# Audio tower on one core: the feed-forward mixes the values of two examples together every second step, in a loop of 16

### Which function is being tuned?

```python
gate = softmax(relu(x @ Wg1 + bg1) @ Wg2 + bg2)          # x = layernorm(h)
top_w, top_i = top_k(gate, 2); top_w = softmax(top_w)
q, k = split(x @ Wqk + bqk)                              # per expert e: qe, ke of 64 columns
for e in range(3):
    ve  = x @ Wv[e] + bv[e]
    ...                                                  # e == 0: a conv of 3 taps over qe
    att = softmax(causal(qe @ ke.T / 8))                 # 125 x 125
    ys[e] = att @ ve
combined = concat(ys[e] * w_e[e])                        # 125 x 192
h = h + combined @ Wp + bp
```

### What was edited?

- Mixture: at every odd step the products of two examples are issued together, six matmuls into three blocks of 125 columns of one bank; the third expert of the even example goes to partitions 0 to 63 and that of the odd one to partitions 64 to 127. One activation of 128 x 375 copies them out, where two activations per example did. The output products of a pair follow at that step and the next, with the second weight block kept twice, each with zeros in the half that belongs to the other example.
- Tile products of queries and keys: 5, 3, 5, 2 over four steps instead of 4, 4, 4, 3.
- Value bias: the values have a 126th row that holds bv (loaded once by DMA), and the probabilities have a 126th column that holds the row sum, which is scaled and transposed with them. The bias matmul of three bf16 parts remains for the 32 gate columns, and comes last in its group.
- Output bias: GpSimd adds bp to h, one 125 x 192 addition per step.
- The loop is of 16 steps and runs 3 times; the residual addition comes one step later (a skew of 16).

```diff
-ATT_SKEW, FFN_SKEW = 12, 15
+ATT_SKEW, FFN_SKEW = 12, 16
-        f_bparts = sb("f_bparts", [128, DIM + NH], bf16)
-        f_wp = sb("f_wp", [128, 2, DIM])
+        f_bparts = sb("f_bparts", [128, NH], bf16)
+        f_bp = sb("f_bp", [S, DIM])
+        f_wp = sb("f_wp", [128, 3, DIM])
...
-    ramp = -(-FFN_SKEW // 8)
+    ramp = -(-FFN_SKEW // 16)
...
-    with eng.Fori(ramp, BATCH // 8) as i:
-        for j in range(8):
-            mix(i * 8 + j, j, i)
+    with eng.Fori(ramp, BATCH // 16) as i:
+        for j in range(16):
+            mix(i * 16 + j, j, i)
...
-    vv = [sb(f"f_v{i}", [S, DIM]) for i in range(8)]
+    veven, vodd = sb("f_veven", [SP, 8, DIM]), sb("f_vodd", [SP, 4, DIM])
-    prob = [sb(f"f_prob{i}", [S, NE, S]) for i in range(2)]
-    probT = [sb(f"f_probT{i}", [S, NE, S]) for i in range(2)]
-    mixT = [sb(f"f_mixT{i}", [128, 2, S]) for i in range(2)]
+    prob = [sb(f"f_prob{i}", [S, NE, SP]) for i in range(2)]
+    probT = [sb(f"f_probT{i}", [SP, NE, S]) for i in range(2)]
+    mixT = [sb(f"f_mixT{i}", [128, 3, S]) for i in range(2)]
...
-    ZS, ZT, VS, TL, TA, CV, LG, SC, PT, MX, OT, OA = 1, 2, 6, 6, 8, 9, 10, 12, 13, 14, 14, FFN_SKEW
+    ZS, ZT, VS, TL, TA, CV, LG, SC, PT, MX, OT, OA = 1, 2, 6, 6, 8, 9, 10, 12, 13, 14, 15, FFN_SKEW
+    PORTIONS = (0, 5, 8, 13, 15)
...
     def sync(sp):
+        for dst, n in ((veven, 8), (vodd, 4)):
+            src = bv[:, 0:DIM].rearrange("a (b n) -> a b n", b=1).broadcast_to([1, n, DIM])
+            sp.dma_start(dst[S:SP, :, :], src).then_inc(bv_in, 16)
...
             b = t - MX
-            if there(b, BATCH):
+            if (j - MX) % 2 and there(b, BATCH):
...
-                x, y = vv[(j - MX) % 8], probT[(j - MX) % 2]
-                nc.tensor.matmul(B_MIX[0:HD, 0:S], x[:, 0:HD], y[:, 0, :], start=True, stop=True)
-                nc.tensor.matmul(B_MIX[HD:128, 0:S], x[:, HD:128], y[:, 1, :], start=True, stop=True)
-                nc.tensor.matmul(B_MIX[0:HD, S:2 * S], x[:, 128:DIM], y[:, 2, :], start=True, stop=True)\
+                for n, x, y in ((0, even, probT[0]), (1, odd, probT[1])):
+                    nc.tensor.matmul(B_MIX[0:HD, n * S:(n + 1) * S], x[:, 0:HD], y[:, 0, :], start=True, stop=True)
+                    nc.tensor.matmul(B_MIX[HD:128, n * S:(n + 1) * S], x[:, HD:128], y[:, 1, :], start=True, stop=True)
+                nc.tensor.matmul(B_MIX[0:HD, 2 * S:3 * S], even[:, 128:DIM], probT[0][:, 2, :], start=True, stop=True)
+                nc.tensor.matmul(B_MIX[HD:128, 2 * S:3 * S], odd[:, 128:DIM], probT[1][:, 2, :], start=True, stop=True)\
                     .then_inc(p["mix"], 1)
...
-                nc.tensor.matmul(B_V[0:S, 0:DIM + NH], onesb[:, 0:S], f_bparts[:, :], start=True, stop=False)
                 for k, (x, w, r) in enumerate(PASSES):
-                    last = nc.tensor.matmul(B_V[0:S, 0:DIM + NH], zpart(x, u, s)[:, 0:S], w[:, r, 2 * DIM:FW],
-                                            start=False, stop=(k == len(PASSES) - 1))
-                last.then_inc(p["v"], 1)
+                    nc.tensor.matmul(B_V[0:S, 0:DIM + NH], zpart(x, u, s)[:, 0:S], w[:, r, 2 * DIM:FW],
+                                     start=(k == 0), stop=(k == len(PASSES) - 1), skip_group_check=True)
+                nc.tensor.matmul(B_V[0:S, DIM:DIM + NH], onesb[:, 0:S], f_bparts[:, :], start=False, stop=True,
+                                 skip_group_check=True).then_inc(p["v"], 1)
...
-                    last = nc.tensor.transpose(B_PT[0:S, e * S:(e + 1) * S], prob[(j - PT) % 2][:, e, :], ident[0:S, 0:S])
+                    last = nc.tensor.transpose(B_PT[0:SP, e * S:(e + 1) * S], prob[(j - PT) % 2][:, e, :], ident[0:S, 0:S])
...
-                for q in range(4 * s, min(4 * s + 4, 15)):
+                for q in range(*PORTIONS[s:s + 2]):
...
-                for n, k in enumerate((128, HD + 1)):
-                    last = nc.tensor.matmul(B_OUT[0:S, 0:DIM], mixT[(j - OT) % 2][0:k, n, :], f_wp[0:k, n, :],
-                                            start=(n == 0), stop=(n == 1))
-                last.then_inc(p["out"], 1)
+                x = mixT[(j - OT) % 4 // 2]
+                nc.tensor.matmul(B_OUT[0:S, 0:DIM], x[:, odd, :], f_wp[:, 0, :], start=True, stop=False)
+                nc.tensor.matmul(B_OUT[0:S, 0:DIM], x[:, 2, :], f_wp[:, 1 + odd, :], start=False, stop=True).then_inc(p["out"], 1)
...
-                nc.scalar.activation(x[:, 0, :], B_MIX[:, 0:S], ACT.Copy)
-                nc.scalar.activation(x[0:HD, 1, :], B_MIX[0:HD, S:2 * S], ACT.Copy).then_inc(a["mixT"], 1)
+            if (j - MX) % 2 and there(b, BATCH):
+                act.wait_ge(p["mix"], pairs(i, j, MX) + 1)
+                nc.scalar.activation(mixT[(j - MX) % 4 // 2][:, :, :], B_MIX[:, 0:3 * S].rearrange("p (n s) -> p n s", n=3),
+                                     ACT.Copy).then_inc(a["mixT"], 1)
...
-                    last = nc.scalar.activation(prob[u][:, e, :], B_S[0:S, e * S:(e + 1) * S], ACT.Exp, bias=nmax[u][:, e:e + 1],
-                                                accum_out=den[u][:, e:e + 1])
+                    last = nc.scalar.activation(prob[u][:, e, 0:S], B_S[0:S, e * S:(e + 1) * S], ACT.Exp, bias=nmax[u][:, e:e + 1],
+                                                accum_out=prob[u][:, e, S:SP])
...
+            b = t - 2
+            if there(b, BATCH):
+                if not there(t, BATCH):
+                    pool.wait_ge(d["z"], b + 1)
+                nc.gpsimd.tensor_tensor(h_all[:, b, 0:DIM], h_all[:, b, 0:DIM], f_bp[:, :], ALU.add).then_inc(g["resid"], 1)
```

More of the change, by code:

```diff
@@ L110, in audio_tower @@
         f_w = tmp("f_w", [128, 2, FW])
-        f_bvg = tmp("f_bvg", [3, DIM + NH])
+        f_bg = tmp("f_bg", [3, NH])
         y_all = tmp("y_all", [S, BATCH, NY])
@@ L151, in audio_tower @@
             (f_w[64:128, 1, :], ins["f_w"][128:DIM, :]), (f_bqk[:, :], ins["f_bqk"]),
-            (f_bvg[:, :], ins["f_bvg"].broadcast_to([3, DIM + NH])),
+            (f_bg[:, :], ins["f_bvg"][:, DIM:DIM + NH].broadcast_to([3, NH])),
             (f_wp[:, 0, :], ins["f_wp"][0:128, :]), (f_wp[0:HD, 1, :], ins["f_wp"][128:DIM, :]),
-            (f_wp[HD:HD + 1, 1, :], ins["f_bp"]),
+            (f_wp[HD:128, 2, :], ins["f_wp"][128:DIM, :]), (f_bp[:, :], ins["f_bp"].broadcast_to([S, DIM])),
             (f_wg2[:, :, :].rearrange("p e n -> p (e n)"), ins["f_wg2"].broadcast_to([S, NE * (NH + 1)])),
@@ L198, in _ @@
                 att["sync"](sp)
-                pipeline(sp, mix["sync"](sp), BATCH, 8, FFN_SKEW)
+                pipeline(sp, mix["sync"](sp), BATCH, 16, FFN_SKEW)
                 sp.wait_ge(mix["stored"], 16 * BATCH)
@@ L217, in both @@
                     att0(b, b % 4, b // 4)
-                    mix0(t, t % 8, t // 8)
+                    mix0(t, t % 16, t // 16)
                     att1(b, b % 4, b // 4)
-                    mix1(t, t % 8, t // 8)
-                    mix2(t, t % 8, t // 8)
+                    mix1(t, t % 16, t // 16)
+                    mix2(t, t % 16, t // 16)
                 joined(pe, att_step, mix_step, both)
@@ L322, in joined @@
         att(t, t % 4, t // 4)
-    ramp = -(-FFN_SKEW // 8)
+    ramp = -(-FFN_SKEW // 16)
     if before is not None:
         before(start)
-    for t in range(8 * ramp):
+    for t in range(16 * ramp):
         both(start + t, t)
-    with eng.Fori(ramp, BATCH // 8) as i:
-        for j in range(8):
-            mix(i * 8 + j, j, i)
+    with eng.Fori(ramp, BATCH // 16) as i:
+        for j in range(16):
+            mix(i * 16 + j, j, i)
     for t in range(BATCH, BATCH + FFN_SKEW):
-        mix(t, t % 8, t // 8)
+        mix(t, t % 16, t // 16)
 def there(t, items):
@@ L384, in tokens @@
     xg, x_in, frames = v["xg"], v["x_in"], v["frames"]
-    f_w, f_wh, f_wl, f_bvg, f_bparts, less_b = (v[n] for n in ("f_w", "f_wh", "f_wl", "f_bvg", "f_bparts", "less_b"))
+    f_w, f_wh, f_wl, f_bg, f_bparts, less_b = (v[n] for n in ("f_w", "f_wh", "f_wl", "f_bg", "f_bparts", "less_b"))
     f_bqk, f_bqs, f_cb, f_cbs = (v[n] for n in ("f_bqk", "f_bqs", "f_cb", "f_cbs"))
@@ L405, in tokens @@
     yrest = sb("yrest", [S, G, NY])
-    bp0, bp1 = sb("bp0", [3, DIM + NH], bf16), sb("bp1", [3, DIM + NH], bf16)
-    brest, bless = sb("brest", [3, DIM + NH]), sb("bless", [3, DIM + NH])
+    bp0, bp1 = sb("bp0", [3, NH], bf16), sb("bp1", [3, NH], bf16)
+    brest, bless = sb("brest", [3, NH]), sb("bless", [3, NH])
     first_log = sb("first_log", [128, 1])
@@ L638, in mixing @@
                 if t in (15, 16):
-                    part, whole = ((bp0, f_bvg), (bp1, brest))[t - 15]
+                    part, whole = ((bp0, f_bg), (bp1, brest))[t - 15]
                     if t == 15:
@@ L1187, in ffn_tiles @@
     nmax = [sb(f"f_nmax{i}", [S, NE]) for i in range(2)]
-    den = [sb(f"f_den{i}", [S, NE]) for i in range(2)]
     rden = [sb(f"f_rden{i}", [S, NE]) for i in range(2)]
@@ L1221, in ffn @@
```

(66 more changed lines are left out.)

6 lines of the change are left out of this document (3 added, 3 removed).

### What did one profiled run look like?

How to read it: one execution, slowest core, us unless ns; L and a number is a source line. 1 busy time by engine, 2 the same in 40 slices (tenths; PEclk the granted TensorE clock), 3 DMA queues, 4 the chain that set the end, 5 groups by cost and what they waited for, 6 DMA issues and landing times.

```text
span 639.6 us, 18784 instructions
## 1 busy us (share of the span) xinstructions
PE 605.2 (95%) x5389; PEld 486.4 (76%) x5389; DVE 537.0 (84%) x1746; ACT 514.3 (80%) x1645; POOL 319.9 (50%) x553
## 2 busy tenths in 40 slices
PE   5998678999999999999999899999999999999997
PEld 2564335788888888888877688888888888988875
DVE  1689879999999999999987788888888888888663
ACT  2899737999999999999997577887777877887764
POOL 2336765987777777777785233333333233333120
PEclk9999857999999999999999999999999999999999
DMA  4420000000000000000000000000000000000001
GB/s 120 122 73 14 4 2 0 3 3 0 0 0 0 0 0 0 0 0 0 0 3 2 2 8 23 23 24 24 23 19 24 24 24 19 24 24 24 28 24 37
DMA packets 19903, 11.84 MB, mean 19 GB/s; under 512 B 10302, under 2 KB 19576, under 8 KB 19868
## 3 DMA queue, kind: packets, MB, share of 16 engines
q1 hardware_dynamic: 19310, 11.27, 6.5%
q10 hardware_dynamic: 558, 0.14, 0.1%
HBM read 5.15 MB, written 6.14 MB: 18 GB/s over the span
## 4 chain that ended last, share of the span: by engine, by line
PE 73%; DVE 8%; issue 2%; ACT 2%; DVEq 0%; POOL 0%; ACTq 0%; POOLq 0%
PE bank L1341 8%; PE bank L846 7%; PE bank L1293 7%; PE bank L958 6%; PE bank L1354 6%; PE bank L945 6%; PE bank L1317 5%; PE bank L1304 3%; PE bank L854 3%; PE bank L1327 3%; PE bank L1276 2%; PE bank L1315 2%; PE bank L884 2%; PE bank L861 2%; PE bank L1306 2%
## 5 line engine op out<-in xcount | busy, mean ns | idle before, releaser
L1162 POOL TENSOR_TENSOR kl<-kf,kh 125x768 f16<-125x768 f32 x64 | 105.1, 1642 | 9.4 <-POOL kh L1156 1.1
L1561 POOL TENSOR_TENSOR f_rstd<-f_vare,neg_half 125x1 f32<-125x1 f32 x64 | 35.9, 561 | 126.5 <-DVE f_vare L1480 126.3
L974 ACT ACTIVATE kf<-bank,ln 125x384 f32<-125x384 f32 x128 | 74.3, 582 | 10.5 <-PE bank L854 5.5
L979 ACT ACTIVATE qf<-bank,ln 128x375 f32<-128x375 f32 x128 | 73.5, 574 | 1.7 <-PE bank L861 0.3
L1156 POOL CAST kh<-kf 125x768 f16<-125x768 f32 x64 | 52.6, 822 | 41.2 <-ACT kf L974 41.0
L1405 ACT ACTIVATE f_prob<-bank,f_nmax 125x125 f32<-125x125 f32 x192 | 66.8, 357 | 1.8 <-DVE f_nmax L1476 1.3
L1032 DVE TENSOR_REDUCE mxk<-bank 125x6 f32<-125x384 f32 x128 | 65.3, 551 | 2.2 <-PE bank L846 0.8
L1032 DVE TENSOR_REDUCE mx_all<-bank 125x384 f32 (+1 forms) x128 | 67.0, 529 | 0.1
L1069 DVE TENSOR_REDUCE cbd<-bank 64x90 f32<-64x270 f32 x128 | 55.3, 432 | 0.9
L958 PE MATMUL bank<-w_vo,rnT 84*125 84x192 f32 x256 | 52.6, 328 | 1.8 <-ACT rnT L1020 1.8
L1354 PE MATMUL bank<-f_wp,f_mixT 128*125 128x192 f32 (+1 forms) x256 | 52.9, 328 | 0.5 <-ACT f_mixT L1395 0.5
(11 more groups left out here) (228 smaller groups left out, 2103.6 us busy)
## 6 DMA issues: line engine op xcount, KB each, us to landing
out<-h_all SPq DMA_DIRECT2D x64, 93.8 KB
xg<-in_x SPq DMA_DIRECT2D x16, 195.3 KB
f_w<-in_f_w SPq DMA_DIRECT2D x1, 304.0 KB
f_w<-in_f_w SPq DMA_DIRECT2D x2, 152.0 KB
wqk_a<-in_wq SPq DMA_DIRECT2D x1, 144.0 KB
wqk_a<-in_wk SPq DMA_DIRECT2D x1, 144.0 KB
wv_a<-in_wv SPq DMA_DIRECT2D x1, 144.0 KB
projb<-in_projb SPq DMA_DIRECT2D x1, 144.0 KB
```

Source lines behind the costliest of these rows:

```text
L974: nc.scalar.activation(kf[u % 2][:, half * HALF:(half + 1) * HALF], B_X[half][0:S, 0:HALF], ACT.Exp, bias=ln4[0:S, :]).then_inc(a["ek"], 1)
L979: nc.scalar.activation(qf[u % 4][:, 3 * half:3 * half + 3, 0:S], B_X[half][:, 0:3 * S].rearrange("p (n s) -> p n s", n=3), ACT.Exp, bias=l ...
L1162: nc.gpsimd.tensor_tensor(kl[(j - KQ) % 2][0:S, :], kf[(j - KQ) % 2][:, :], kh[(j - KQ) % 2][0:S, :], ALU.subtract).then_inc(g["kl"], 1)
```

### What were the times without the change?

| what | value |
|---|---|
| time, median of 3 runs | 640.94 us (640.8 to 644.36) |
| the profiled execution, its own time | 641.4 us |
| its span | 639.6 us |
| granted TensorE clock, mean | 0.973 |
| PE busy | 605.2 us (95%) |
| DVE busy | 537.0 us (84%) |
| ACT busy | 514.3 us (80%) |
| POOL busy | 319.9 us (50%) |
| chain that ended last | PE 73%, DVE 8%, ACT 2%, issue 2% |

### What was predicted before the run?

The prediction took PE to bound the feed-forward stage (busy 30.00 of 30 us). From 641 us it took 16 for PE's saving and added 4 for VectorE's uneven steps and the drain: 629 us, 8 times in 10 between 620 and 640.

### Faster or slower?

The kernel now needs 0.89% more time.

The changed kernel takes 647.15 us (646.46 to 650.86, 7 runs) against 641.84 us for the kernel before in the same comparison: a ratio of 1.0089, with an interval of 1.0065 to 1.0112. It is slower by 0.9%. The profiled span went from 639.6 to 645.3 us.

A forecast was written before the change was run, and what follows sets the result against it.

The forecast's parts named there:

- the price of the added GpSimd operation: VectorE's uneven steps, beside one more GpSimd addition per step, were to take back perhaps 3 us.
- that slack: VectorE's wait for the output product, 20.9 us in 200, read as about 0.45 us per step.
- the saving on PE: Mixture and bias matmul on PE together: 0.25 us per step less, times 64 examples 16 us.
- the mixture of a pair: On PE, three side-by-side blocks, about 0.85 us instead of 1.16 for two examples: 0.31 per pair or 0.16 per step less.
- The bias matmul: On PE, 32 columns instead of 224: about 0.06 us instead of about 0.15, so 0.09 less per step.
- The rival named in the prediction: Loop of 16 loads code each turn, some microseconds, while VectorE holds the step: about 649 us; slower by over 1%: 0.09.
- The drain: At the kernel's end the later residual step costs about 1 us, the last two examples being mixed together.

### Why was the prediction wrong, and which part of it held?

**The step that failed was the price of the added GpSimd operation.** The prediction forecast 629 us: 16 us saved on PE, and about 3 us taken back by VectorE "beside one more GpSimd addition per step". The kernel took 647.15 us, 5.3 us more than the kernel before it. Without that one addition of 125 x 192 per step, and with all the rest of the change, it took 631.16 us, 10.6 us less than the kernel before. So the addition costs 16.0 us, not a part of 3. The sum had no term for what the addition does on GpSimd, which was busy for only 10.40 us in 30. Two things about it don't show in that busy share.

**First, its place in an engine's list.** GpSimd also makes the gate weights, a chain of small operations that ends in f_keep, and VectorE waits for f_keep once in four steps. The addition stood ahead of its last three operations. With the addition moved behind them in every fourth step, the kernel took 640.21 us, 6.9 us less, and the wait fell from 1.77 to 1.19 us per four steps. The chain was already VectorE's longest GpSimd wait before the change (7.5 us in 200, 0.62 each), and it grew even without the addition (10.0 us in 200, 0.77 each). A shorter step reaches a chain of fixed length sooner; that is the likely reason, but no run tests it.

**Second, what it does to the engine beside it.** While GpSimd adds, VectorE's convolutions take 1069 instead of 725 ns and 808 instead of 527 ns, about 1.0 us per four steps. They fell back to 725 and 527 ns when the addition was left out, and also when it was kept but started earlier in the step, at the end of the row maximum; that kernel took 637.23 us. The Trainium skill, in the page "SBUF — State Buffer", section "Who interferes with whom", states that VectorE and GpSimd share one pair of SBUF ports, that a VectorE instruction with two SBUF inputs contends with a GpSimd instruction that reads SBUF, and that a reduction never contends on this chip. By that rule the traces agree: the convolution steps with two SBUF inputs went from 725 to 1069 ns, f_mixw, also with two, took 0.69 instead of 0.15 us where GpSimd's long product ran beside it, and f_zTh, a subtraction with one input in PSUM and one in SBUF, started while the addition of that last kernel ran and kept its 0.29 us. The row maxima stayed at 512 to 516 ns in every kernel, but no addition overlapped more than 0.31 us of one, so they test the rule little. These rows of the changed kernel, VectorE and GpSimd, show the second case:

```profile
515.52 0.69 DVE L1472 TENSOR_TENSOR f_mixw<-f_rden,f_top 125x3 f32<-125x3 f32 x1
```
```profile
515.23 0.96 POOL L1564 TENSOR_TENSOR f_gprod<-f_hid,f_wg 125x396 f32<-125x396 f32 x1 [0.24 <-ACT f_hid L1428]
```

An operation on three numbers per row ends at 516.21, where the product ends at 516.19. Before the change the product mostly fell into VectorE's idle time, and f_mixw took 151 ns in the mean against 289 now. Without the addition it took 215, so about half of that growth comes from the rest of the change.

VectorE's busy and idle time per four steps, examples 16 to 48, sets the two side by side:

| kernel | four steps, us | VectorE busy | VectorE idle |
|---|---|---|---|
| without the addition | 16.16 | 14.16 | 2.01 |
| addition behind the chain in every fourth step | 16.82 | 15.13 | 1.69 |
| the changed kernel | 17.40 | 15.18 | 2.22 |

From the first row to the second only the operations grew, by 0.97 us, and 0.32 us less idle time took up a part of it. From the second to the third it is nearly all idle time, the longer wait for f_keep. So the 9.0 us that remained when the place was mended come from the stretched operations, and the 6.9 us from the place. The variant at 637.23 us changed both at once and can't tell them apart.

**The same addition costs more once PE no longer bounds.** Put alone on the kernel before, without any change of PE's shapes, it cost 8.3 us (650.21 against 641.87), in the changed kernel 16.0 us. Before, VectorE had 20.9 us of waiting for PE in 200 us, which took up a part. The prediction read that slack as 0.45 us per step, but the shorter PE step uses up part of the same slack: without the addition VectorE's wait for the output product is down to 10.7 us in 200. With the addition it is gone from the list of waits, and four steps take 17.40 us instead of 16.16. On the kernel before they take 17.55 with the addition instead of 16.96: with it, VectorE and its wait for GpSimd set the step in both kernels, and PE's saving is nearly lost.

**What held: the saving on PE.** The prediction priced the mixture of a pair at 0.85 us against 1.16. In the kernel without the addition it takes 501.71 to 502.51, 0.80 us (start, duration):

```profile
501.71 0.32 PE L1318 MATMUL bank<-f_probT,f_veven 126*64 126x125 f32 x1
...
502.51 0.37 PE L1331 MATMUL bank<-f_wh,f_zTh 128*125 128x224 f32 x1
...
502.71 0.27 PE L1331 MATMUL bank<-f_wl,f_zTh 128*125 128x224 f32 x1
...
503.15 0.18 PE L1333 MATMUL bank<-f_bparts,onesb 128*125 128x32 bf16 x1
503.18 0.52 PE L1344 MATMUL bank<-ident,f_prob 125*126 125x125 f32 x3
```

That is 0.18 us per step against 0.16 forecast. The bias matmul was over-priced: 0.09 us per step were to be saved. The stretch of values and bias took 0.70 us before (522.35 to 523.05) and takes 0.67 us now (502.51 to 503.18). Of the 0.26 us from the bias matmul to the second value pass only 0.07 belonged to the bias matmul (522.35 to 522.42); the first value pass took 0.19 us then (522.42 to 522.61) and 0.20 now (502.51 to 502.71), where 0.11 was assumed. The narrow matmul costs 0.03 us (503.15 to 503.18). Together 0.21 us instead of 0.25 (0.18 and 0.03), which agrees with the four steps: 16.96 to 16.16 us, 0.20 per step. Without the addition the kernel is 10.6 us faster than before; the prediction had 12.

The two rows of before that this rests on:

```profile
522.42 0.35 PE L1317 MATMUL bank<-f_wh,f_zTh 128*125 128x224 f32 x1
...
523.05 0.49 PE L1327 MATMUL bank<-ident,f_prob 125*125 125x125 f32 x3
```

**The rival named in the prediction had the right side and the wrong cause.** It gave 649 us, from a loop of 16 that would load code at each turn, with VectorE holding the step. The loop of 16 alone on the kernel before took 641.74 against 641.73 us. VectorE does hold the step, but the loop has no part in it, and that 649 lies close to 647.15 is luck.

**The drain.** It was priced at 1 us. From the last example's f_rden to the end of the span the changed kernel needs 9.1 us instead of 7.6, so 1.5 us, with shorter steps ahead of it.

### What carries over to other kernels?

An operation given to a half-idle engine has two prices that its busy share doesn't show: what stands behind it in that engine's list with somebody waiting, and which operations of the neighbour it runs beside. Look up both in the timeline before the move: find the chain on the receiving engine that another engine waits for, and put the new work behind its end; then see which VectorE operations would share the time, and let it fall beside those that keep their time beside it; here that was a subtraction that reads PSUM and one tensor in SBUF. When the bounding engine gets faster, the slack of the others shrinks, so the new kernel absorbs less of a cost than the old one did (here the same addition took 8.3 us in the old and 16.0 us in the new).

### What did the runs show of the hardware that was not expected?

In this kernel an fp32 product of 64 rows between products of 128 costs far more than one of 65. The kernel before took 661.90 us with the second output product at 64 rows and 650.21 us at 65, with the addition on GpSimd in both: 11.7 us for one row less of work. In the trace PE's weight loads paused 0.23 us ahead of the 64-row product and 0.23 us behind it in each step (10.0 us for 44 each). The two pauses add up to more than 11.7 us over 64 examples, but with 65 rows PE was no longer what held the step, so the difference of the times is less than the price of the pauses. With 64 rows PE was busy all the time, and the kernel was 20.2 us slower than the one before the change. The same kind of pause, 0.17 us, stands behind the mixture, whose weights are 64 columns wide, in every kernel here, and pairing two examples halves how often it comes (47 times in 200 us before, 23 after). The Trainium skill, in the page "TensorEngine Tiling (Array Packing)", section "Key Properties", states that a change of tiling mode drains TensorE; the pauses agree, and these traces give them a size.

VectorE's tensor_scalar with a single SBUF input is also stretched beside GpSimd: the first convolution step from 527 to 808 ns, and f_z from 0.37 to 0.67 us where it started 0.05 us behind the addition (503.22 and 503.17, in the kernel with the addition ahead of f_rstd). In the changed kernel f_z starts ahead of the addition and keeps its 0.37 us, while the addition takes 0.70 instead of 0.59 us. Undisturbed, 500 elements take 527 ns and 192 take 371, so each further element costs 156 / 308 = 0.51 ns and 371 less 192 of these leaves a start of 274 ns. For the step with two inputs an estimate from its 725 ns less the same start gives 451 ns for 500 elements, 0.90 ns each. The step with one input thus needs little more than half the time per element. The page "SBUF — State Buffer" of the Trainium skill, in its section "Who interferes with whom", says that tensor_scalar can enter a mode that takes both ports for one input and contends then; the two rates agree with it.
